# A fused normalisation, attention, expert and recurrence kernel: eight kinds of VectorE work handed to ScalarE and GpSimd

## The diff under test

The copy `pvs<-pv` and the high half `t_hi` of the expert input go from VectorE to ScalarE. The low half `t_lo`, the scaling of the residual `x2`, `xn` of chunks 1 to 3, and the query words of chunks 1 to 3 go from VectorE to GpSimd. There the query words stand behind the key words in the same event. The order of the list stays.

```diff
--- before.py
+++ after.py
@@ -459,6 +459,14 @@
                         pool.memset(vaug[:, :, :], 1.0).then_inc(ones_set, 1)
                         pool.memset(kpad_words[:, 0, :], 0.0).then_inc(kpad_zeroed, 1)
                         pool.memset(kpad_words[:, 1, :], 0.0).then_inc(kpad_zeroed, 1)
+                elif event == "xn" and at[0]:
+
+                    n, = at
+                    pool.wait_ge(norm_steps, 6 * n + 6)
+                    for t in range(TILES):
+                        i = TILES * n + t
+                        pool.tensor_scalar(xn[:, i, :], xin[:, i, :], mv[:, n, t, 0:1], sc[:, n, 1, t:t + 1],
+                                           ALU.subtract, ALU.mult).then_inc(xn_done, 1)
                 elif event == "split":
 
                     n, = at
@@ -474,6 +482,18 @@
                         pool.tensor_copy(kst[:, :, 3:5, :], spread(r, 2)).then_inc(ksplit_steps, 1)
                         pool.wait_ge(ksplit_steps, S + 4)
                         pool.tensor_tensor(kst[:, :, 5, :], r, kst[:, :, 3, :], ALU.subtract).then_inc(ksplit_steps, 1)
+                        S, a, r, q = 7 * n, A1[:, 0], A2[:, 0], qst[:, n % 2]
+                        pool.tensor_tensor(a, a, r, ALU.add).then_inc(qsplit_steps, 1)
+                        pool.memset(q[:, :, 6, :], 0.0).then_inc(qsplit_steps, 1)
+                        pool.wait_ge(qsplit_steps, S + 2)
+                        pool.tensor_copy(q[:, :, 0:4:3, :], spread(a, 2)).then_inc(qsplit_steps, 1)
+                        pool.tensor_copy(q[:, :, 5, :], a).then_inc(qsplit_steps, 1)
+                        pool.wait_ge(qsplit_steps, S + 4)
+                        pool.tensor_tensor(r, a, q[:, :, 0, :], ALU.subtract).then_inc(qsplit_steps, 1)
+                        pool.wait_ge(qsplit_steps, S + 5)
+                        pool.tensor_copy(q[:, :, 1:5:3, :], spread(r, 2)).then_inc(qsplit_steps, 1)
+                        pool.wait_ge(qsplit_steps, S + 6)
+                        pool.tensor_tensor(q[:, :, 2, :], r, q[:, :, 1, :], ALU.subtract).then_inc(qsplit_steps, 1)
                 elif event == "wsplit":
 
                     k, = at
@@ -529,6 +549,16 @@
                         .then_inc(rms_steps, 1)
                     pool.wait_ge(rms_steps, S + 3)
                     pool.tensor_tensor(rs[:, n, 2], rs[:, n, 1], half[:, :], ALU.pow).then_inc(rms_steps, 1)
+                elif event == "tT":
+                    n, = at
+                    pool.wait_ge(rms_steps, 4 * n + 4)
+                    pool.tensor_tensor(x2[:, :, :], x2[:, :, :], rs[:, n, 2][:, :, None].broadcast_to([128, TILES, D]),
+                                       ALU.mult).then_inc(t4_done, 1)
+                elif event == "router":
+                    n, = at
+                    pool.wait_ge(t_split, 2 * n + 1)
+                    pool.tensor_tensor(t_lo[:, n, :], tTf[:, :], t_hi[:, n, :].bitcast(fp32), ALU.subtract)\
+                        .then_inc(t_split, 1)
                 elif event == "moe_silu":
 
                     n, k = at
@@ -607,6 +637,12 @@
                     act.activation(P[:, quad % 2, heads[0]:heads[-1] + 1, 0:w],
                                    s2[s % 2][:, 0:w * len(heads)].rearrange("p (j q) -> p j q", q=w),
                                    ACT.Exp, scale=0.5).then_inc(exp_done, 1)
+                elif event == "pvout":
+                    u, = at
+                    act.wait_ge(pv_done, QUADS_TO[u])
+                    if u:
+                        act.wait_ge(misc_full, MISC[("oT", u - 1)] + 1)
+                    act.activation(pvs[:, :], pv[:, :], ACT.Copy).then_inc(pv_evac, 1)
                 elif event == "oTT":
                     evacuate(oT[:, :], misc[0:LAT, :], ("oTT", *at))
                 elif event == "tT":
@@ -614,6 +650,10 @@
                     if n:
                         act.wait_ge(t_split, 2 * n)
                     evacuate(tTf[:, :], misc[:, :], ("tT", n), scale=cols[:, 1:2])
+                elif event == "router":
+                    n, = at
+                    act.wait_ge(misc_free, MISC[("tT", n)] + 1)
+                    act.activation(t_hi[:, n, :], tTf[:, :], ACT.Copy).then_inc(t_split, 1)
                 elif event == "gate" and at[1] == 2:
                     n = at[0]
                     act.wait_ge(gate_steps, 14 * n + 2)
@@ -676,6 +716,8 @@
                         dve.bn_aggr(mv[:, n, t, :], st[:, n, t, :]).then_inc(moments_done, 1)
                 elif event == "xn":
                     n, = at
+                    if n:
+                        continue
                     dve.wait_ge(norm_steps, 6 * n + 2)
                     for t in range(TILES):
                         i = TILES * n + t
@@ -742,10 +786,6 @@
                     src = s1[f % 2][:, 0:stride * len(heads)].rearrange("p (j c) -> p j c", c=stride)[:, :, 0:L]
                     dve.tensor_reduce(negm[:, u % 2, t, heads[0]:heads[-1] + 1], src, axis=AX.X, op=ALU.max,
                                       negate=True).then_inc(s1_free, 1)
-                elif event == "pvout":
-                    u, = at
-                    dve.wait_ge(pv_done, QUADS_TO[u])
-                    dve.tensor_copy(pvs[:, :], pv[:, :]).then_inc(pv_evac, 1)
                 elif event == "oT":
 
                     u, = at
@@ -771,24 +811,14 @@
                     dve.wait_ge(rms_steps, 4 * n + 1)
                     dve.tensor_reduce(rs[:, n, 0], tTf[:, :].rearrange("p (t d) -> p t d", t=TILES), axis=AX.X,
                                       op=ALU.add).then_inc(ss_done, 1)
-                elif event == "tT":
-                    n, = at
-                    dve.wait_ge(rms_steps, 4 * n + 4)
-                    dve.tensor_tensor(x2[:, :, :], x2[:, :, :], rs[:, n, 2][:, :, None].broadcast_to([128, TILES, D]),
-                                      ALU.mult).then_inc(t4_done, 1)
                 elif event == "router":
 
                     n, = at
-                    dve.wait_ge(misc_free, MISC[("tT", n)] + 1)
-                    dve.tensor_copy(t_hi[:, n, :], tTf[:, :]).then_inc(t_split, 1)
                     take(("router", n))
                     if n:
                         dve.wait_ge(gate_exp, n)
                     dve.tensor_copy(lg[:, :, :], misc[:, 0:TILES * EXPERTS].rearrange("p (t e) -> p t e", t=TILES))\
                         .then_inc(misc_free, 1)
-                    dve.wait_ge(t_split, 2 * n + 1)
-                    dve.tensor_tensor(t_lo[:, n, :], tTf[:, :], t_hi[:, n, :].bitcast(fp32), ALU.subtract)\
-                        .then_inc(t_split, 1)
                 elif event == "gate" and at[1] != 2:
 
                     n, k = at
```

## The program it belongs to

```python
xn = layernorm(x)
h  = rmsnorm(xn) * g1
c  = h @ w_down                                # 64 features
q, k, v = rope(c @ wq), rope(c @ wk), c @ wv   # 16 heads of 4
attn = softmax(causal(q @ k.T / 2))
r  = xn + (attn @ v) @ w_up
t  = rmsnorm(r) * g2                           # the residual scaled per token
gate = top2(softmax(t @ router_w))
y  = sum_e gate_e * (silu(t @ w1_e) * (t @ w3_e)) @ w2_e
out = x + recurrence_branch(xn) + r + y
```

## Baseline

| what | value |
|---|---|
| median of 3 | 524.76 us (524.64 to 525.9) |
| profiled execution, its own time | 523.57 us |
| span of its trace | 521.7 us |
| busy: TensorE, VectorE, ScalarE, GpSimd | 451.0, 334.0, 259.9, 220.0 us |
| chain that ended last: PE, DVE, ACT, POOL | 64%, 16%, 10%, 3% |
| VectorE's seven query-word instructions of chunk 1 | 39.72 to 43.27 us |
| VectorE's copy `pvs<-pv` | 16 times, 685 ns |
| ScalarE's copy of the same tile at the end of the expert stage | 589 ns |
| GpSimd, one operation on two 128x512 f32 operands | 1.28 us |

### Its profile

The page is one execution under the profiler, slowest core; times in us unless marked ns, Lnnn a source line. Parts: engine busy times, 40 slices in busy tenths (PEclk is TensorE's granted clock), DMA queues, the critical chain, the costliest instruction groups (busy, mean ns, idle before and its releaser), DMA issues.

```text
span 521.7 us, 7531 instructions
## 1 busy us (share of the span) xinstructions
PE 451.0 (86%) x2725; PEld 236.7 (45%) x2758; DVE 334.0 (64%) x569; ACT 259.9 (50%) x458; POOL 220.0 (42%) x292
## 2 busy tenths in 40 slices
PE   3465997998889889987899899889998998998996
PEld 2343543434343334553334343235565665665563
DVE  2857679896958675679997877014683653553463
ACT  2112765675576657753577567763623423423421
POOL 6513353357420422352203122036475485476464
PEclk9978999999999999999999999999999999999999
DMA  3062100000001000100004000031004003000000
GB/s 97 0 200 104 41 3 0 1 1 1 1 1 42 0 3 0 43 2 0 3 1 162 1 1 1 3 119 43 0 1 182 1 0 162 21 1 0 21 0 20
DMA packets 9155, 16.75 MB, mean 32 GB/s; under 512 B 1504, under 2 KB 8352, under 8 KB 8352
## 3 DMA queue, kind: packets, MB, share of 16 engines
q1 hardware_dynamic: 8016, 16.06, 9.1%
q10 hardware_dynamic: 1104, 0.22, 0.2%
HBM read 13.06 MB, written 1.11 MB: 27 GB/s over the span
## 4 chain that ended last, share of the span: by engine, by line
PE 64%; DVE 16%; ACT 10%; issue 4%; POOL 3%; DMA 1%; SPq 0%; ACTq 0%; POOLq 0%; DVEq 0%
PE pv L1001 12%; PE s L983 9%; PE pv L1075 9%; DVE negm L743 8%; ACT P L607 6%; PE s L1063 5%; PE s L1065 5%; PE s L1064 5%; PE s L957 5%; PE s L954 3%; ACT qkT L581 2%; PE s L959 2%; PE misc L1010 1%; PE misc L925 1%; PE misc L1081 1%
## 5 line engine op out<-in xcount | busy, mean ns | idle before, releaser
L607 ACT ACTIVATE P<-s 128x512 f32<-128x512 f32 (+1 forms) x304 | 165.9, 574 | 94.0 <-PE s L983 91.0
L743 DVE TENSOR_REDUCE negm<-s 128x1 f32<-128x640 f32 (+6 forms) x176 | 176.8, 1026 | 50.4 <-PE s L959 48.9
L541 POOL TENSOR_TENSOR gated_sb<-silu_sb,gate_all 128x512 f32<-128x512 f32 x64 | 84.5, 1324 | 60.9 <-ACT silu_sb L632 49.0
L983 PE MATMUL s<-q2T,kpad_words 128*128 128x512 bf16 (+3 forms) x367 | 101.7, 326 | 6.7 <-ACT P L607 4.2
L515 POOL TENSOR_SCALAR_AFFINE_SELECT P<-P 128x512 f32<-128x512 f32 x64 | 41.2, 645 | 145.1 <-ACT P L607 145.1
L1001 PE MATMUL pv<-P,vaug 128*32 128x512 f32 (+3 forms) x768 | 81.8, 498 | 4.5 <-POOL P L515 3.9
L632 ACT ACTIVATE silu_sb<-s 128x512 f32<-128x512 f32 x64 | 38.2, 599 | 92.0 <-PE s L1065 91.5
L957 PE MATMUL s<-kpad_words,qkT 128*128 128x128 bf16 (+3 forms) x254 | 69.7, 308 | 6.9 <-DVE negm L743 5.1
L1063 PE MATMUL s<-t_hi,w_hi 128*128 128x512 f32 x128 | 73.0, 571 | 0.0
L1075 PE MATMUL pv<-hid,w_sb 128*128 128x512 f32 x128 | 66.9, 605 | 7.0 <-ACT pvs L638 4.1
L983 PEld LDWEIGHTS s<-q2T,kpad_words 128*128 128x128 bf16 x384 | 32.5, 98 | 72.5 <-ACT P L607 59.4
(11 more groups left out here) (164 smaller groups left out, 462.1 us busy)
## 6 DMA issues: line engine op xcount, KB each, us to landing
gate_all<-gate_rows SPq DMA_DIRECT2D x4, 2048.0 KB, 7.3
kpad_words<-qkT SPq DMA_DIRECT2D x16, 128.0 KB, 2.5
kpad_words<-in_w SPq DMA_DIRECT2D x1, 2048.0 KB, 7.7
xin<-in_x SPq DMA_DIRECT2D x4, 256.0 KB, 4.6
w_sb<-in_w SPq DMA_DIRECT2D x1, 1024.0 KB, 9.6
out<-rec SPq DMA_DIRECT2D x2, 256.0 KB, 2.3
out<-A SPq DMA_DIRECT2D x2, 256.0 KB, 2.4
W_sb<-in_W SPq DMA_DIRECT2D x1, 128.0 KB, 9.4
```

The source lines that it names most:

```text
L541: pool.tensor_tensor(gated_sb[:, e % 2], silu_sb[:, e % 2], gate_all[:, n % 2, k // 2, :], ALU.mult)\
L607: act.activation(P[:, quad % 2, heads[0]:heads[-1] + 1, 0:w], s2[s % 2][:, 0:w * len(heads)].rearrange("p (j q) -> p j q", q=w), ACT.Exp, ...
L743: dve.tensor_reduce(negm[:, u % 2, t, heads[0]:heads[-1] + 1], src, axis=AX.X, op=ALU.max, negate=True).then_inc(s1_free, 1)
L983: last = pe.matmul(s2[s % 2][:, w * i:w * (i + 1)], part[:, GH * g + j, 128 * (kt % TILES):128 * (kt % TILES + 1)], q2T[:, u % 2, CHUNK - ...
```

## A guess before measuring

TensorE was taken to set the pace, VectorE close behind. Gains of 5.4 us less 3.0 returned by GpSimd gave -2.4, plus -0.4 from fewer VectorE queues: 522.0 us, range 515.5 to 528.0.

## Timing with the edit

New time over old: 1.018, so slower.

The changed kernel takes 534.46 us (533.35 to 535.36, 4 runs) against 524.7 us for the kernel before (4 runs). The ratio is 1.018, with a 95% interval of 1.0154 to 1.0205, so it is slower by about 9.8 us. The diff moves six kinds of work, not the eight that the title names.

A forecast was written before the change was run, and what follows sets the result against it.

The forecast's parts named there:

- -2.4 us for chunk 2: Chunk 1's units, where chunk 2's work stands: `xn` leaves VectorE's part of the chain, winning 2.4 us.
- +0.5 us for chunk 3: Chunk 3: `xn` on GpSimd ahead of a mask costs 0.5 us.
- goes wholly: Chunk 2's `xn`, on the chain with 2.4 us on VectorE, was to vanish from it entirely (-2.4).
- only its waits can be won: Chunk 1's units: TensorE, busy 79.2 of 90 us, runs at full clock, so only its waits can shrink.
- "nothing" on balance: Accumulator copy on ScalarE: -0.3 us per odd-chunk unit, +0.3 per even-chunk unit, 8 of each, cancelling.
- the likeliest way to be slower: Copy delays exponentials 0.6 us in all 16 units, GpSimd's late masks return nothing: about 534 us; slower had chance 0.27.
- Half of that way: Half the loss from copy-delayed exponentials and late GpSimd masks, put at 528 us.
- -2 for chunk 2: Chunk 1's units: chunk 2's query words, about 3.5 us on VectorE, stop holding up maxima, winning 2 us.
- +1 and +1.5 for chunks 1 and 3: GpSimd's query words delay unit 0's maxima words, net +1 us, and chunk 3's mask, +1.5 after earlier fills.
- the stretch that the forecast had in mind: Units of chunk 1, where chunk 2's work stands and VectorE was to lose most work.
- The residual scaling: -1: Chunk 1's units: taking the 1.1 us residual scaling off VectorE wins 1 us.

## Review

### Why the prediction was wrong

It forecast 522.0 us, in a range of 515.5 to 528.0, and gave a slower kernel a chance of 0.27; measured were 534.46. Lateness below is how much later than in the kernel before ScalarE copies a unit's transposed query words (`q2T`).

The main cause is the normalised input `xn` of chunks 1 to 3 on GpSimd. With that put back alone, everything else as changed, the kernel took 525.76 us against 524.41 for the kernel before. With that moved alone it took 532.74 us, 8.3 of the 9.8 us lost. The forecast counted it as -2.4 us for chunk 2, nothing for chunk 1 and +0.5 us for chunk 3. When moved alone it added 3.1 us of lateness for chunk 1, 3.0 for chunk 2 and 1.5 to 1.8 for chunk 3.

**The step that failed: that chunk 2's `xn` lay on the chain with 2.4 us and "goes wholly", with no price for it on GpSimd in chunks 1 and 2.** In the kernel before, the chain goes from `xn` to the maxima that stand behind it on VectorE. It was on the chain because it held that engine, and this hold did go. But `xn` had a second reader, TensorE's transposes, which also waited for it, and the chain names only one. The chain before, and TensorE's timeline in the same place:

```profile
111.85 2.40 DVE xn L682 x4
114.24 2.28 DVE negm L743 x2
```

```profile
114.30 0.66 PE L919 MATMUL misc<-idf,xn 128*128 128x128 f32 x4 [0.24 <-DVE xn L682]
...
116.10 1.06 PE L1001 MATMUL pv<-P,vaug 128*32 128x512 f32 x8
```

The transposes had waited 0.24 us, so there was no room for `xn` to come later. On GpSimd it came later in three ways:

- Length. Each of its instructions takes GpSimd 0.79 us, where VectorE's median was 0.34, so a chunk's four take 3.13 us. The price was never put into the sum. The Trainium skill ("GPSIMD Engine Reference", "Engine selection") says of elementwise work on GpSimd that "1-input is roughly line-rate". For this small instruction, with one tensor input, the trace shows 2.3 times VectorE's time, and the measurement decides. For a cast of 128x512 to bf16 the two engines are closer: 0.61 us on GpSimd, and medians of 0.63 and 0.81 us on VectorE at its two places (0.43 at the least).
- Start. On VectorE it waited for two of the six small steps of the statistics. On GpSimd it comes after all six, 27.15 us in chunk 1 against 25.47.
- Place. In chunk 2 GpSimd had the last small step done at 113.9 us, but a piece of weight splitting came first in its order, which waited 2.0 us for ScalarE and took 1.28. So `xn` ran from 117.17 to 120.3 us. That ended 6.1 us later than on VectorE (114.2), and 3.9 of them were the lateness that the kernel had there already. TensorE waited 2.42 us, as its timeline shows:

```profile
117.34 0.60 PE L1013 MATMUL s<-q2T,kpad_words 128*128 128x384 bf16 x2
120.36 0.66 PE L949 MATMUL misc<-idf,xn 128*128 128x128 f32 x4 [2.42 <-POOL xn L468]
...
121.81 1.93 PE L1031 MATMUL pv<-P,vaug 128*32 128x512 f32 x8
```

That an instruction of the same length costs nothing in chunks 1 and 2 if it starts early enough was shown by issuing `xn` on GpSimd right behind the second small step: these chunks then lost nothing that lasted, and the kernel took 529.87 us against 524.86. Chunk 3 became dearer, 4.5 us, because a due mask now stood behind the four instructions. So late start and length together make the loss; no run shortened the instruction.

**A clock that fell with the wait.** The last row above is eight products in 1.93 us; the same eight took 1.06 before (116.10). The windows of the kernel after, around that wait (start and end, length, busy us of PE, PE's weight loads, DVE, ACT and POOL, granted clock, DMA share, GB/s):

```profile
114.00:117.00 3.00, 3.00 (x18) 0.97 (x18) 2.35 (x2) 2.68 (x5) 1.10 (x1) 1.00 0.00 0
117.00:120.40 3.40, 0.92 (x6) 0.34 (x4) 1.23 (x1) 1.36 (x3) 3.40 (x6) 1.00 0.00 0
120.40:124.00 3.60, 3.60 (x18) 1.27 (x19) 0.82 (x1) 1.09 (x2) 2.10 (x6) 0.58 0.00 0
124.00:127.00 3.00, 3.00 (x34) 1.43 (x32) 1.40 (x2) 2.03 (x4) 0.63 (x1) 0.93 0.00 0
```

TensorE was busy 0.92 of 3.4 us, and in the next 3.6 us its granted clock is 0.58, so most of that ran at 1.2 instead of 2.4 GHz. That is 0.9 us on the eight products alone, on top of the wait. The forecast said "only its waits can be won" and didn't ask what a new wait would do to the clock. The Trainium skill ("TensorE: Matmul & The Clock Gate", "What's actually happening") says that the slow level is the default and activity releases it. The trace agrees as far as it goes: with TensorE busy throughout, the granted clock is back at 0.93 from 124 to 127 us.

**The accumulator copy: "nothing" on balance.** For the units this held. With the copy alone on ScalarE the kernel took 525.63 us against 524.41, and its lateness fell from 2.3 us at unit 1 to 0.5 at unit 15, so the copy doesn't hold up exponentials by 0.6 us per unit. The forecast had named just that, with GpSimd's late masks, as the likeliest way to be slower, at about 534 us. The measured time came out there by luck: the mechanism isn't there. (Half of that way is 4.6 us and gives 529.4, not the 528 that was written.) What was missed is the end. The last copy waits for the last mask and product, and the 1.28 us table load of the expert stage, which used to run in that wait, now stands behind it. In the kernel before the load ran from 347.83 us, right behind the last exponential, while the last mask and product were made. In the kernel after it runs from 357.82 us, 1.9 us behind the last exponential, and TensorE waits for the first expert product:

```profile
361.83 1.12 PE L1105 MATMUL pv<-hid,w_sb 128*128 128x512 f32 x2 [1.94 <-DVE hid L878]
```

With `xn` back on VectorE, putting the last copy back too took the kernel from 0.2% slower than the kernel before to 0.4% faster (522.39 us against 524.86), and 1.9 us of the growth of lateness after unit 15 went. The Trainium skill ("ScalarE: Activation LUTs", "What ACT_TABLE_LOAD costs") has about 1283 ns for the load, which this trace shows as 1.28 us.

**The query words: -2 for chunk 2, +1 and +1.5 for chunks 1 and 3.** GpSimd's time was sized a little high: forecast about 5.1 us, measured 4.3 (45.27 to 49.5 us). Moved alone they gave 525.21 us against 524.41, a ratio of 1.0018, and held up the mask of chunk 3 by about 1.2 us beyond the lateness already there, where 2.6 were forecast; nothing of it shows behind that unit. The gain of 2 us didn't come from them alone (0.6 us between units 5 and 6). But with everything moved except `xn`, the kernel wins 2.3 us between these two units, in the stretch that the forecast had in mind. Which of the moved pieces make up that sum wasn't tried.

**The residual scaling: -1.** No run moved it alone. In the kernel after, the lateness grows by 1.5 us between units 10 and 11, where chunk 1's residual is scaled. TensorE's transposes of it, first in the kernel after, then in the one with `xn` back on VectorE:

```profile
236.54 0.68 PE L1062 MATMUL misc<-idf,x 128*128 128x128 f32 x4 [0.65 <-POOL x L555]
...
227.81 0.66 PE L1052 MATMUL misc<-idf,x 128*128 128x128 f32 x4 [0.65 <-POOL x L547]
```

The wait for the scaling is 0.65 us in both, and so is nearly the one before it for a mask (1.20 and 1.18 us). Up to here the first kernel is 8.7 us behind the second, and 10.3 us at 240.7 us. In between its granted clock is 0.58 (236.5 to 240 us), where the other has 1.00. So the jump is the clock and not the scaling, which without it neither wins nor loses there (-1.3 to -1.4 us).

What was right: TensorE is the engine that sets the pace, and freeing VectorE is worth little more than 2 us. With `xn` and the last copy left on VectorE, the rest of the change made the kernel 0.4% faster (522.39 us against 524.86), 2.5 us, the size that was forecast for the whole, though from other terms.

### What to carry to other kernels

A step on the chain names one follower; look for every reader of its result. Here the chain showed the next work of the same engine, and left out the transposes on TensorE, which also waited (0.24 us). Moving a step to a free but slower engine frees the first follower and delays the second, by the difference in length and by whatever stands before the step in the new engine's order. Follow each moved instruction to its new neighbours: what it must now wait behind (here a weight split), what now waits behind it (a mask, a table load), for every chunk and for the last round too.

### What the runs showed of the hardware

- A wait of 2.42 us of TensorE was followed by a stretch of 3.6 us at a mean granted clock of 0.58; a wait of 4.09 us in chunk 3, with `xn` issued earlier on GpSimd, by 5 us at 0.66. In the kernel before, the clock is 1.00 in the same stretches.
- The same shorter wait was followed by either clock. Ahead of the first expert products TensorE waited 1.94 us in the changed kernel and with `xn` back on VectorE, and the next 4 us ran at 1.00; with only the accumulator copy moved it waited 1.95 us, and the next 3.7 us ran at 0.56. Two waits of 1.2 and 0.65 us close together in chunk 1's end were followed by 1.00 in one kernel and by 3.5 us at 0.58 in another. That was worth about 1.6 us each time.
- In the first 60 us the granted clock also differs between executions in which TensorE's work is the same: from 20 to 30 us it was 1.00 in the profiled execution of the kernel before and 0.50 with only the query words moved, which changes nothing before 38 us. From 50 to 60 us it was 1.00 and 0.73. The lateness of 1.7 us that the latter kernel shows from unit 8 on is of the size of this, so differences below some 2 us that arise before unit 1 aren't put down to the change here.
- VectorE's `xn` instruction has a median of 0.34 us and one of 1.375 us. The four of chunk 2 ran from 111.76 us and took 2.48 us together, while GpSimd's weight split ran from 112.03 us for 1.28. The Trainium skill ("SBUF — State Buffer", "SBUF: two separate sides") describes an exclusive lock on a pair of ports that VectorE and GpSimd share, held for a whole instruction; the one long instruction beside a GpSimd instruction of 1.28 us fits that, though no run took the overlap away. In chunks 1 and 3, with only small instructions of GpSimd beside them, the four took 1.1 us.
